# State products of four groups together in six PSUM banks, the lower block of each Toeplitz slot copied by ScalarE, and the last stage's weights loaded in pieces

**Profiler page.** One profiled execution on the slowest core, in us unless ns is written; L12 is line 12 of the kernel. 1 busy time (PEld: TensorE's weight loads), 2 busy tenths in 40 slices (PEclk: granted clock), 3 DMA queues, 4 the chain that ended last, 5 costly groups with the idle time before them and its releaser, 6 DMA issues. The chain is left out here.

```text
span 814.5 us, 24628 instructions
## 1 busy us (share of the span) xinstructions
PE 727.5 (89%) x10031; PEld 494.9 (61%) x10031; DVE 540.6 (66%) x1198; ACT 438.9 (54%) x957; POOL 470.0 (58%) x657
## 2 busy tenths in 40 slices
PE   5778888889999898978769999999999999999974
PEld 4757777857799877756544555455555555555541
DVE  7857877634543368523454478888888888887766
ACT  1747973100012471100123698888888888888863
POOL 5645636622355517515148988877777777787500
PEclk9999999998999999987889999999999999999986
DMA  8958300388700002386760301322223322221113
GB/s 235 322 192 300 116 17 8 75 179 198 184 4 4 4 16 61 70 192 162 184 213 28 104 1 54 103 103 89 94 84 99 104 103 80 100 81 53 52 61 121
DMA packets 111903, 86.54 MB, mean 106 GB/s; under 512 B 49840, under 2 KB 83248, under 8 KB 111792
## 3 DMA queue, kind: packets, MB, share of 16 engines
q1 hardware_dynamic: 111792, 84.99, 35.3%
HBM read 67.67 MB, written 17.30 MB: 104 GB/s over the span
## 5 line engine op out<-in xcount | busy, mean ns | idle before, releaser
L1197 PE MATMUL PS<-arenaC,arenaA 128*128 128x512 f32 x512 | 242.5, 607 | 0.0
L395 POOL TENSOR_TENSOR arenaC<-arenaA,par 128x512 f32<-128x512 f32 x104 | 107.3, 1040 | 83.7 <-ACT arenaA L599 41.7
L1197 PEld LDWEIGHTS PS<-arenaC,arenaA 128*128 128x128 f32 x512 | 90.4, 191 | 88.0 <-issue 83.5
L1065 PE MATMUL PS<-arenaA,arenaC 64*64 64x80 f32 x1792 | 120.8, 236 | 19.8 <-DVE arenaC L764 15.2
L655 ACT ACTIVATE arenaA<-PS,ffc 128x256 f32<-128x256 f32 x256 | 128.3, 576 | 17.2 <-PE PS L1244 15.0
L963 DVE SCALAR_TENSOR_TENSOR PS<-arenaA,ffc,PS 128x256 f32<-128x256 f32 x224 | 108.9, 486 | 26.6 <-ACT arenaA L655 8.2
L1068 PE MATMUL PS<-arenaA,arenaC 64*64 64x64 f32 x1792 | 118.6, 221 | 0.5 <-issue 0.5
L1065 PEld LDWEIGHTS PS<-arenaA,arenaC 64*64 64x64 f32 x1792 | 94.2, 139 | 27.8 <-DVE arenaC L764 18.2
L776 DVE TENSOR_TENSOR XY<-PS,arenaA 128x256 f32<-128x256 f32 x128 | 48.4, 420 | 86.3 <-PE PS L1171 86.3
L764 DVE STREAM_TRANSPOSE arenaC<-arenaC 128x512 f32<-128x512 f32 x104 | 72.6, 703 | 41.9 <-POOL arenaC L395 38.1
L1068 PEld LDWEIGHTS PS<-arenaA,arenaC 64*64 64x64 f32 x1792 | 98.4, 137 | 0.0
(11 more groups left out here) (182 smaller groups left out, 1171.7 us busy)
## 6 DMA issues: line engine op xcount, KB each, us to landing
arenaC<-kernel_taps SPq DMA_DIRECT2D x64, 256.0 KB, 4.0
XY<-in_L_attn_x SPq DMA_DIRECT2D x38, 256.0 KB, 5.4
arenaC<-kernel_taps SPq DMA_DIRECT2D x64, 128.0 KB, 4.1
arenaC<-in_L_attn_x SPq DMA_DIRECT2D x15, 512.0 KB, 3.6
out<-arenaC SPq DMA_DIRECT2D x15, 512.0 KB, 2.7
arenaC<-in_L_attn_x SPq DMA_DIRECT2D x26, 256.0 KB, 4.3
XY<-in_L_wmod SPq DMA_DIRECT2D x6, 1024.0 KB, 8.3
XY<-in_L_attn_x SPq DMA_DIRECT2D x11, 512.0 KB, 3.8
```

What stands on the lines that cost most here:

```text
L395: gp.tensor_tensor(BDs[:, step % BDR, :, :].rearrange("p g (a m) -> p g a m", m=NS), src, msk, ALU.mult).then_inc(S["bdp_r"], 1)
L1065: pe.matmul(pv_ps(r)[e:e + BW, j, 0:LW + NS], BDTs[e:e + BW, b, j, :], PV[e:e + BW, g, PW - LW:PW + NS], start=True, stop=True)
L1197: mm = pe.matmul(PS[:, 2 + t, :], zT[:, u % 2, q, t * P:(t + 1) * P], WoT[:, q, :], start=False, stop=(q == QB - 1))
```

**Timings so far.**

- median of the runs: 815.25 us (813.36 to 817.13)
- the profiled execution: 816.46 us, span 814.5 us
- granted TensorE clock, mean: 0.957
- PE busy: 727.5 us (89%)
- DVE busy: 540.6 us (66%)
- ACT busy: 438.9 us (54%)
- POOL busy: 470.0 us (58%)
- first half's output stage, L1166 and L1171: 159.74 to 224.8 us
- second half's output stage: 336.58 to 416.9 us

**Reference program.**

```python
h = _layernorm(x, axis=-1) * (1 + ca) + sa
def step(h, x_t):
    h = jnp.einsum('dnm,bdm->bdn', A, h) + Bm[None] * x_t[..., None]
    y_t = jnp.einsum('dn,bdn->bd', Cm, h) + Dm * x_t
...
y = _gelu_exact(_layernorm(y, ln_w, ln_b)) @ W_out.T + b_out
x = x + ga * (h + y)
h = _layernorm(x, axis=-1) * (1 + cb) + sb
s = jnp.einsum('btd,dm->btm', h, Win) + bin_
g = jnp.einsum('btmh,mh->btm', relu(s[..., None] * W1 + b1), W2) + b2
x = x + gb * (jnp.einsum('btm,md->btd', g, Wout) + bout)
```

**Modification.** State products are made for four groups in one run of eight matmuls (four first parts, then four second parts) into banks `(g + 2) % 6`, instead of four matmuls for two groups into banks `g % 4`. Only the upper 64 rows of a Toeplitz slot are loaded by DMA; the lower block, which equals a part of the upper rows, is written by ScalarE, and TensorE waits for that. The last stage's weights are loaded elsewhere: the feed-forward columns before the second half's output stage, the bias rows, Wo (in four pieces) and Wout from ScalarE's queue during it. `WoN` and `WoT` take one place, `C0[:, 2048:4096]`, and `WoT` is read as four blocks of 128. The preparing steps move to other groups.

```diff
-        WoN = A0[:, 4608:6656].rearrange("p (o d) -> p o d", o=QB)
-        WoT = C0[:, 2048:4096].rearrange("p (q d) -> p q d", q=QB)
+        WoN = C0[:, 2048:4096].rearrange("p (o d) -> p o d", o=QB)
+        WoT = C0[:, 2048:4096].rearrange("p (o q d) -> p q o d", o=QB, q=QB)
...
+        def t_bank(g):
+            return (g + 2) % 6
...
             for half in range(HALVES):
+                if half:
+                    load_ffn_columns()
...
+                if half:
+                    sp.wait_ge(S["yb_mm"], HALVES)
+                    sp.dma_start(WinS[:, :, :], Win_in.rearrange("(q p) m -> p q m", p=P)).then_inc(S["ld_w"], 16)
...
                     upper = bass.AP(kscr.tensor, row * 2 * L, [[1, M], [2 * L, GC], [1, L]])
-                    lower = bass.AP(kscr.tensor, row * 2 * L + M, [[1, M], [2 * L, GC], [1, M]])
                     sp.dma_start(Tring[n % TR][0:M, :, :], upper).then_inc(t_ld[n % TR], 16)
-                    sp.dma_start(Tring[n % TR][M:P, :, 0:M], lower).then_inc(t_ld[n % TR], 16)
...
-                    if half == HALVES - 1:
-                        load_last_weights(g)
...
                     if g >= 4:
-                        gp.wait_ge(S["o_mm"], 4 * ((n - 4) // 2 + 1))
+                        gp.wait_ge(S["o_mm"], 8 * (n // 4 - 1) + 4 + n % 4 + 1)
...
-                    if half == HALVES - 1 and g == 13:
-                        gp.wait_ge(S["ld_w"], 16 * 15)
+                    if half == HALVES - 1 and g == 3:
+                        gp.wait_ge(S["ld_b"], 32)
                         chain(gp.tensor_tensor(b1row, b1row, SA, ALU.add))
...
+            def late_weights(g):
+
+                if g == 0:
+                    act.wait_ge(S["lvl_mm"], HALVES * HSTEPS)
+                    act.dma_start(b1row, bo_in.partition_broadcast(P)).then_inc(S["ld_b"], 16)
+                    act.dma_start(b2row, bout_in.partition_broadcast(P)).then_inc(S["ld_b"], 16)
+                if g in (3, 6, 9, 12):
+                    o = g // 3 - 1
+                    act.dma_start(WoN[:, o, :], Wo_in[o * P:(o + 1) * P, :]).then_inc(S["ld_wo"], 16)
...
+                if g in (16, 17):
+                    a = M * (g - 16)
+                    act.dma_start(WoutN[a:a + M, :], Wout_in).then_inc(S["ld_wout"], 16)
...
+                for g in range(HG):
+                    if half == HALVES - 1:
+                        late_weights(g)
+                    n = half * HG + g
+                    act.wait_ge(t_ld[n % TR], 16 * (n // TR + 1))
+                    act.activation(Tring[n % TR][M:P, :, 0:M], Tring[n % TR][0:M, :, M:L], ACT.Copy).then_inc(S["tc_r"], 1)
...
-                    if half == HALVES - 1 and 24 <= g < 24 + QB:
+                    if half == HALVES - 1 and 20 <= g < 20 + QB:
...
-                    if g % 2 == 0:
-                        if g >= 4:
-                            pe.wait_ge(S["y_ev"], n - 2)
-                        pe.wait_ge(S["bdh_r"], n + 2)
-                        for i in range(2):
-                            if i:
-                                pe.wait_ge(S["o_mm"], 2 * n + 2)
-                            for e in range(2):
-                                gi, ci = g + e, slice(256 * (i ^ e), 256 * (i ^ e) + 256)
-                                ri = slice(BW * (i ^ e), BW * (i ^ e) + BW)
-                                pe.matmul(PS[:, gi % 4, ci], WP[ri, gi, 1:L + 1], BDH[ri, gi % 4, :, :], start=(i == 0), stop=False,
+                    if g % 4 == 0:
+                        for k in range(8):
+                            i, e = k // 4, k % 4
+                            if i == 0 and e % 2 == 0:
+                                if g >= 4:
+                                    pe.wait_ge(S["y_ev"], n + e - 4)
+                                pe.wait_ge(S["bdh_r"], n + e + 2)
+                            elif e % 2 == 0:
+                                pe.wait_ge(S["o_mm"], 2 * n + e + 2)
+                            gi, h = g + e, (i + e) % 2
+                            ci, ri = slice(256 * h, 256 * h + 256), slice(BW * h, BW * h + BW)
+                            pe.matmul(PS[:, t_bank(gi), ci], WP[ri, gi, 1:L + 1], BDH[ri, gi % 4, :, :], start=(i == 0), stop=False,
                                           skip_group_check=True).then_inc(S["o_mm"], 1)
-                    pe.wait_ge(t_ld[n % TR], 32 * (n // TR + 1))
+                    pe.wait_ge(S["tc_r"], n + 1)
...
-                    mm = pe.matmul(PS[:, 2 + t, :], zT[:, u % 2, q, t * P:(t + 1) * P], WoT[:, q, :], start=False,
+                    mm = pe.matmul(PS[:, 2 + t, :], zT[:, u % 2, q, t * P:(t + 1) * P], WoT[:, q, :, :], start=False,
                                    stop=(q == QB - 1))
```

More of the change, by code:

```diff
@@ L213, in adaln_ssm_kernel @@
                      "ksa_r", "ktt_mm", "ktt_ev", "yb_mm", "yb_ev", "sums_r", "sb_r", "ua_r",
-                     "bdp_r", "bdt_r", "lvl_mm", "lvl_ev", "scan_h", "cm_r", "kz_r", "tz_r", "k_mm", "ld_k0", "mix_r", "mix_mm", "kt_r", "k_saved",
+                     "bdp_r", "bdt_r", "lvl_mm", "lvl_ev", "scan_h", "cm_r", "kz_r", "tz_r", "tc_r", "k_mm", "ld_k0", "mix_r", "mix_mm", "kt_r", "k_saved",
                      "ut_mm", "ut_ev", "u_mm", "u_ev", "bdh_r", "o_mm", "t_mm", "y_ev", "bz_r",
-                     "ld_wo", "wo_tr", "wo_ev", "ld_w", "prep_r", "prep_mm", "rows_r", "part_r", "split_r", "ebs_r", "warm_r",
+                     "ld_wo", "ld_b", "ld_wout", "wo_tr", "wo_ev", "ld_w", "prep_r", "prep_mm", "rows_r", "part_r", "split_r", "ebs_r", "warm_r",
                      "ty_mm", "gelu_r", "o1_mm", "x2_r", "yst", "yr_r", "yh_r", "x2st", "x2rs", "xh2_r", "tx_mm", "xT_r",
@@ L273, in _, with load_ffn_columns @@
                     sp.dma_start(wm[i], wv[:, :, j * D:(j + 1) * D]).then_inc(ld_wm[j], 16)
-            def load_last_weights(g):
+            def load_ffn_columns():
                 with nc.allow_non_contiguous_dma(reason="columns of a few hundred elements"):
[L278 to L284, removed]
+                    for a in (0, 64):
+                        rows = slice(a, a + 64)
                         for dst, src in ((W1c, W1_in), (b1c, b1_in), (W2c, W2_in)):
                             sp.dma_start(dst[rows, :], src).then_inc(S["ld_w"], 16)
-                    if g in (7, 8):
-                        rows = slice(64 * (g - 7), 64 * (g - 6))
                         sp.dma_start(b2c[rows, :], b2_in.rearrange("(m a) -> m a", a=1)).then_inc(S["ld_w"], 16)
                         sp.dma_start(binc[rows, :], bin_in.rearrange("(m a) -> m a", a=1)).then_inc(S["ld_w"], 16)
[L291 to L297, removed]
             for half in range(HALVES):
+                if half:
+                    load_ffn_columns()
                 sp.wait_ge(S["kt_r"], 2 * (half + 1))
@@ L455, in _ @@
                     if g >= 4:
-                        gp.wait_ge(S["o_mm"], 4 * ((n - 4) // 2 + 1))
+                        gp.wait_ge(S["o_mm"], 8 * (n // 4 - 1) + 4 + n % 4 + 1)
                     gp.tensor_tensor(BDH[:, g % 4, :, 1:NC], PV[:, g, H0:H0 + NC - 1].unsqueeze(1).to_broadcast([P, 4, NC - 1]),
                                      par4[:, :].unsqueeze(2).to_broadcast([P, 4, NC - 1]), ALU.mult).then_inc(S["bdh_r"], 1)
-                    if half == 0 and g == HG - 6:
+                    if half == 0 and g == HG - 5:
                         for i in range(AHEAD):
                             power_blocks(1, i)
-                    if half == HALVES - 1 and g == 13:
-                        gp.wait_ge(S["ld_w"], 16 * 15)
+                    if half == HALVES - 1 and g == 3:
+                        gp.wait_ge(S["ld_b"], 32)
                         chain(gp.tensor_tensor(b1row, b1row, SA, ALU.add))
-                    if half == HALVES - 1 and g == 14:
+                    if half == HALVES - 1 and g == 7:
                         gp.tensor_tensor(b1row, b1row, GA, ALU.mult).then_inc(S["rows_r"], 1)
-                    if half == HALVES - 1 and g == 15:
+                    if half == HALVES - 1 and g == 11:
                         gp.tensor_tensor(b2row, b2row, GB, ALU.mult).then_inc(S["rows_r"], 1)
                         gp.wait_ge(S["rows_r"], 2)
-                    if half == HALVES - 1 and g == 16:
+                    if half == HALVES - 1 and g == 15:
+                        gp.tensor_tensor(Grow, CA1, GA, ALU.mult).then_inc(S["rows_r"], 1)
+                    if half == HALVES - 1 and g == 23:
+                        gp.wait_ge(S["ld_wout"], 32)
                         gp.tensor_tensor(WoutS, WoutN, GB, ALU.mult).then_inc(S["rows_r"], 1)
-                    if half == HALVES - 1 and g == 17:
-                        gp.tensor_tensor(Grow, CA1, GA, ALU.mult).then_inc(S["rows_r"], 1)
                         gp.wait_ge(S["rows_r"], 4)
@@ L555, in mod_rows @@
                     act.activation(GA, PS[:, 6, :], ACT.Copy).then_inc(S["row_ev"], 1)
+            def late_weights(g):
```

(60 more changed lines are left out.)

**After the run.** The edit saved 3.3% of the run time.

| | before | after |
|---|---|---|
| median of the runs | 814.08 us (806.77 to 818.73, 10 runs) | 784.73 us (782.80 to 792.09, 11 runs) |
| the profiled execution | 816.46 us, span 814.5 us | 784.44 us, span 782.5 us |
| first output stage | 159.7 to 224.7, 65.0 us | 158.8 to 214.6, 55.8 us |
| between the stages | 111.9 us | 111.9 us |
| second output stage | 336.6 to 416.9, 80.3 us | 326.5 to 384.6, 58.1 us |

The ratio of after to before is 0.9665, 95% interval 0.9622 to 0.9707. In the two traces the kernel is 32 us shorter: 9 us come from the first output stage and 22 from the second; the other parts last as long as they did, to within 1 us.

A forecast was written before the change was run, and what follows sets the result against it. The prediction took TensorE, when fed, to bound the two output stages. First stage 65 to about 53 us and second 80 to about 59, with its transposes and preparation, made 33 us less: 782 us, range 771 to 799.

The forecast's parts named there:

- Where and how much: Two output stages: first 65 to about 53 us, second 80 to about 59; last stage keeps its work; 782 us total.
- State products of four groups in one run: TensorE, output stages: four groups at 2.1 us against 2.86, 0.75 us for each of 16 runs, 12 us.
- Toeplitz slots and stalls: Output stages: lighter slot loads cut waits and low clock, 20 to 22 us back.
- 8 us of stalls: Both output stages: stalls with their clock still left after the change, 8 us.
- a slot's round of 5.9 us: Toeplitz slots: 1.05 products, 4.0 landing, 0.8 copy, 5.9 us, fits closely in TensorE's 6.25 us for four groups.
- 29.5 us of waits for slots: Output stages before: waiting for Toeplitz slots, 29.5 us in all, makes up most of the lost time with the clock.
- Transfers stop being the limit: Slot loads: 384 to 256 KB a group, two issues to one; DMA, busy 0.79 and 0.72, no longer limits.
- The clock: TensorE, output stages: clock falls after a slot wait, 0.95 in the first and 0.83 in the second, part of the loss.
- the stalls of the second stage: Output stages before: some 25 us lost in the second against 9 in the first, beyond 55.5 us of fed TensorE.
- The way to the other side: Output stages: landing unshrunk, copy behind it, GpSimd held, four groups 7 us; near 815 or 820 us; within 2%: 0.10.

**Why the prediction was right, and which of its terms were not.**

The main cause of the gain: in the two output stages TensorE was short of Toeplitz slots (the ring of four buffers that hold the matrices of the products within a chunk) and of operands, because the queue and the DMA engines that bring the slots carried two transfers a group, and in the second stage the last stage's weights too. Undone one at a time in the changed kernel (784.7 us), the three parts are worth 15.2 us (weights loaded and prepared as before: 799.9 us), 9.5 us (lower block by DMA again: 794.2 us) and 6.1 us (state products in pairs again: 790.9 us), 30.8 together; the whole change is worth 29.4. The changed kernel was timed in other rounds than these three. By each one's ratio to the kernel before they are 14.1, 8.6 and 4.9 us, and the smallest is not clear of the noise.

**Where and how much.** The prediction put the gain in the two output stages, 65 to 53 us and 80 to 59 us, and gave 782 us in all. They became 55.8 and 58.1 us, and the time 784.7 us. The rest of the kernel, its last stage with the new layout of Wo among it, lasts as long as before: 397.0 against 396.8 us.

**State products of four groups in one run, 12 us forecast.** On TensorE four groups take 1.93 us, not the 2.1 assumed, and 2.86 before: 14.9 us over 16 runs of four. In the kernel's time they were worth 6.1 us beside the other two parts, and nothing without them: the kernel before with this part alone took 812.4 us beside 812.5, ratio 1.0017 (0.9981 to 1.0054). The step that failed was to add the products' saving to the slots' as if they were independent. A faster TensorE meets the same slots earlier.

**Toeplitz slots and stalls, 20 to 22 us forecast.** This term came out: lighter slots and moved weights without the four-group products took the kernel from 812.6 to 790.9 us, 21.7 less. (The six banks are in this number and were not priced by themselves.) The forecast left 8 us of stalls in the two stages. Fed in full, TensorE needs 55.5 us a stage with pairs, and about 3 us more in the second for transposes and preparation; the stages of 61.8 and 59.3 us then leave some 7 us lost. With the four-group products a stage fed in full is 46.7 us, the stages last 55.8 and 58.1, and 9.1 and about 8 us are lost, 17 in all. So the stalls were twice the forecast once TensorE was faster.

The prediction's reason for few stalls was that a slot's round of 5.9 us fits into TensorE's 6.25 us for four groups. (Its own terms, 2.1 and twice 2.04, add up to 6.2.) The parts of the round measured 1.0 of products, 4.6 of landing and 0.63 of copy, 6.2 us, against a TensorE period of 5.84 us, so it did not fit. The shorter period, 6.6 us over 16, made good most of the 9 us of extra stalls. That the total came within 3 us of the forecast owes something to luck: two errors nearly cancel.

The prediction also read 29.5 us of waits for slots out of the kernel before and took them as most of the time lost. That number adds the weight loads' waits (16.0 us) to the matmuls' (13.5 us), and many of them are the same wait. Part of what was lost in the second stage was time at the low clock: TensorE was busy 66.6 us in it at a granted clock of 0.85, and 57.7 us at 1.00 in the changed kernel with pairs, which makes the same products in the same way.

**Transfers stop being the limit: half right.** The bytes of a slot fell from 384 to 256 KB and the DMA share from 0.78 and 0.69 to 0.61 and 0.63. With the lower blocks by DMA again the share was 0.85 and 0.88 and the kernel 9.5 us longer. But the landing of a load went from 4.0 to 4.6 us instead of staying. With the copy made only once in each half, 28 of 32 left out, the kernel took 782.4 us: the copy as a link in the slot's round costs some 2 us, no more than the spread of the runs. What is left are mostly waits for the loads themselves (3.7 us in the first stage by the matmuls there). So the sum of a round against a period is not the whole account either, and what makes a landing late stays open.

**The clock.** The prediction counted the low clock behind each wait as part of the loss. The granted clock rose from 0.95 and 0.85 over the whole stages to 1.00 in both. In the kernel before TensorE waited 1.47 us for a slot until 366.0 us and 0.96 us for the next until 368.2 us, and the clock, 1.00 through the first wait and the products behind it, was at half from 369.0 us on. It stayed there through a wait of 2.82 us for operands, and until 378.6 us:

```profile
369.00:369.80 0.80, 0.80 (x16) 0.63 (x12) 0.00 (x0) 0.00 (x0) 0.80 (x1) 0.50 0.94 225
...
372.60:378.60 6.00, 5.90 (x72) 4.53 (x72) 1.46 (x4) 0.63 (x1) 5.84 (x7) 0.50 0.17 44
```

That is 1.2 of 2.4 GHz, and state products of two groups took 2.51 us there instead of 1.50. The Trainium skill, "TensorE: Matmul & The Clock Gate", Part 1, gives the gate two states, 1.2 and 2.4 GHz, the lower one for an idle engine; the traces agree, 0.50 in that stretch and 1.00 in the undisturbed ones. Short waits can be cheaper than one long one: in a kernel with the weights as before but Wo cut in four, three waits of 2.65 us together left the clock at 1.00, and the state products behind them took 2.00 us, where a single wait of 3.65 us had been followed by Toeplitz products of 5.39 us at half clock. At full clock they take some 3.05 us, an estimate between the 2.1 us of two groups and the 4.0 of four. But waits of 1.47 and 0.96 us brought the clock down as well, as above, so short ones are not always free.

**Weights.** The prediction named the stalls of the second stage (25 us against 9) but not their makers. With the weights in their old place, letting GpSimd wait for the bias rows alone and for Wout ten groups later brought the kernel from 799.9 to 795.3 us. From there, issuing eleven transfers (ten small ones and Win) ahead of the stage gave 790.3 us, 5.0 less, and cutting Wo's 1 MB into four gave 793.3 us, 2.0 less. If these add up, about 3.5 us of the 15.2 are left without an experiment of their own: bias rows, Wout and Wo on ScalarE's queue, and their order. Only for the 5.0 us do the single times not overlap. The 799.9 us has a wide interval (0.9764 to 0.9913 of before); by the length of the second stage, 70.6 to 67.9 us, GpSimd's wait is worth 2.7 us rather than 4.6.

**The way to the other side.** The prediction's case against the change had landings that do not shrink, the copy behind them, GpSimd held by the bias rows, and four groups at 7 us, and put its end near 815 us. Most of its conditions came true: the landing was 4.6 us, GpSimd stood 5.42 us in front of the addition to the bias rows and TensorE 1.6 us for the operands of the next groups, and four groups took 7.0 us in the first stage and 7.3 in the second. Its price was wrong, because the kernel before took 8.1 and 10 us for four groups, not 7 (65.0 / 8 and 80.3 / 8).

**What to carry to other kernels.**

When an engine is stalled by its supply, a saving on the engine is paid back as waiting: relieve the supply first, and size the two together, not one by one. A small transfer between the loads of a tight ring costs its issue (0.6 us here) on the path of the next load, so put those ahead of the loop; and don't let an engine that makes operands wait for one semaphore that stands for every weight, when it needs two of them. Where a long wait of TensorE can't be removed, try to cut it into short ones, and read the granted clock behind them: the low clock behind a long one cost up to 2.3 us more here. And before a sum of waits is taken as lost time, read the matmuls' and the weight loads' rows apart.

**What the runs showed of the hardware that was not expected.**

The lower blocks came in packets under 512 B (49,840 such packets before, 16,096 after), the upper ones in larger ones. Yet in the first stage the DMA share per GB/s was the same with and without them: 0.61 at 138 GB/s after, 0.78 at 176 GB/s before:

```profile
159.70:224.80 65.10, 59.44 (x1158) 44.35 (x1160) 27.17 (x70) 0.27 (x1) 18.69 (x30) 0.95 0.78 176
```

Both are 0.0044 of the engines' time for each GB/s. In the second stage, where other transfers run too, it was 0.0042 with them and 0.0040 without. The Trainium skill, "DMA: Bandwidth & Descriptors", Specifications, asks for at least 512 B in a transfer for full rate; in the first stage the share shows no such surcharge, and in the second at most 6%, so what the copy saved was mostly bytes and issues, not a price of small packets.

The landing of a 256 KB load became longer, 4.0 to 4.6 us, although a slot's bytes fell by a third. With pairs of groups in the changed kernel it was 4.0 again, at DMA shares of 0.53 and 0.59 against 0.61 and 0.63. That could point to the loads of four slots now being asked for one after another. But with four groups together and the lower blocks by DMA, where each load is followed by a second one, it was 4.0 us on the kernel before and 4.2 us on the changed one, so the four groups alone do not explain it. The cause stays open.
